# Two graph layers on eight cores: constants in one tensor, x in contiguous parts among the first adjacency tiles, bias block by block, first residual later

## Chip, cores and metric

The kernel runs on the 8 NeuronCores of one Trainium2 chip, each with the same program on its own share of the rows and without any exchange between cores. The metric is the device time in microseconds of the slowest core. Each core has its own copy of all inputs that it reads, in HBM.

## What is computed

Two layers of a graph network over 8192 nodes with 128 features. `adj` is an int32 matrix of zeros and ones.

```python
h = jnp.maximum(_layernorm(x, axis=-1), 0.0)
# layer 0
a = (adj == 1).astype(x.dtype)
deg = jnp.sum(a, axis=1, keepdims=True)
agg = jnp.einsum('ij,jf->if', a, h) / deg
x = x + (agg @ W0.T + b)
h = jnp.maximum(_layernorm(x, axis=-1), 0.0)
# layer 1
wh = h @ W1
e = wh @ a[:F_OUT, :] + (wh @ a[F_OUT:, :]).T
e = jnp.where(e > 0, e, ALPHA * e)
e = jnp.where(adj > 0, e, NEG_BIG)
attention = jax.nn.softmax(e, axis=-1)
x = x + jax.nn.elu(attention @ wh)
```

## The kernel before

**Tiling.** The 8192 rows are 16 blocks of 512 rows; a block is 4 tiles of 128 rows (`TJ`). The adjacency matrix comes as 256 tiles (`STEPS`) of 128 partitions x 2048 int32, 8 KB per partition, 1.049 MB each: 268 MB for every core, since each core computes layer 0 for all rows (layer 1 needs them all) and layer 1 only for its own two blocks. The tiles go through a ring of six buffers, `adj_in` (`ADJ_RING`). A step `g` is one tile.

**A step.** VectorE compares the tile with 1 and writes it as fp16 to `eq`, a ring of four (`equal`, line 625). TensorE multiplies `eq` by `h` in 16 matmuls of 128 x 257 (`aggregate`, line 858): columns 0 to 127 are the high half of the transformed features, 128 to 255 the low half, column 256 is ones and gives the degree. SyncE loads tile `g` when `eq` of tile `g - 6` is made (line 319); for steps of the core's own blocks ScalarE must also have read the tile (`gate`).

**The first part** (16 steps, `p = 0`) makes `h` on the way. For each of 16 chunks `c` of x: `statistics` (VectorE, line 558, two chunks at once, three groups ahead), `std` and `normalize` (ScalarE), `turn` (transposes on TensorE), `features` (ScalarE), `project` (TensorE, line 840), `high_half` (ScalarE), `low_half` (VectorE, line 612), and then `equal(c)` and, one chunk behind, `aggregate(0, c - 1)`. So in VectorE's queue a comparison stands behind the statistics and the low half of its round.

**Later parts.** The parts 1 to 12 are whole blocks of 16 steps, then nine shorter ones. While part `p` is aggregated, the results of part `p - 1` are finished at steps given by `phases(p)`: `residual` (VectorE, lines 651 to 665: degree, scale, eight multiply-adds onto x, statistics of the second layer norm) at step 1, the inverse deviation at step 2, the logits at step 3, and the spreading of the core's own logits at step 5. From part 4 on, attention units (`unpack`, `weights`, `attend`) are placed between the steps by `units_at`.

**Constants.** `w0t_s`, `w1_s`, `a_s` (two rows) and `b_s` are five tiles of 128 x 128 floats. The two rows of `a` and `b0` are spread over the partitions by the transfer itself. SyncE issues w0t first, then x in four pieces of 2, 2, 4 and 8 blocks, in runs of 2 KB per block and partition, then tile 0, then w1, a, a, b0, then tiles 1, 2 and so on. `square_w0` and `scale_w0` need w0t before the first `project`. `logit_weights` (VectorE, lines 597 to 602) reduces w1 with a, and spreads the result into `diag`; it stands behind the first part's last comparison. TensorE then sums `diag` (`spread_wa`) ahead of part 1.

**Bias.** GpSimd adds `b_s` to x in 16 instructions, one per block (line 350), when ScalarE has read all of x (`normed_made` 16), one after the other without a further wait. `residual(p)` waits for the addition of its block (`xb_made`). One subtraction over the core's own rows follows (line 354), which waits for layer norms of part 3 and is read at the end of the program.

## Time and profile before

| | us |
|---|---|
| three runs | 843.9, 845.95, 847.0 |
| median | 845.95 |
| span of the profiled execution, slowest core (6) | 839.3 |
| spans of the eight cores | 830.2 to 839.3 |

No time of its own is listed for the profiled execution beside its span; the three times stand 4.6 to 7.7 us above it. The span goes from the first to the last instruction of a core.

How to read it: times are of one execution. Busy time is that of instructions; a DMA share of 1.00 means that the core's 16 DMA engines had packets in work all the time, and GB/s is what they moved. In the lines of waits, what stands behind the arrow is what ended the wait.

### The profile page before, as it was taken

The numbers are of one execution on the slowest core, as the hardware profiler recorded it, in microseconds if no ns is written. First come the engines' busy times: TensorE is split into PE (matmuls) and PEld (weight loads), VectorE is DVE, ScalarE is ACT, GpSimd is POOL, SyncE is SP. The second block draws the span as 40 slices with busy tenths as digits, with TensorE's granted clock in tenths as the row PEclk, the third lists the DMA queues.
The fourth block names the chain that finished last, engine by engine and source line by source line (L and its number), as shares of the span: only waits on it lengthen the run. The fifth ranks groups of instructions, "written<-read, shape, count | busy, mean of one in ns | idle before, by whom it ended". The sixth has DMA issues, their size and how long they took to land.

```text
span 839.3 us, 13498 instructions; the slowest of 8 cores (830.2 to 839.3 us)
## 1 busy us (share of the span) xinstructions
PE 651.8 (78%) x5358; PEld 544.9 (65%) x5358; DVE 563.8 (67%) x1137; ACT 267.1 (32%) x465; POOL 29.0 (3%) x28
## 2 busy tenths in 40 slices
PE   3697686766769888797888878877776879877886
PEld 2586574544548777686776767766665758766675
DVE  5587947666776766666676666756656567667667
ACT  4484306969920301203030120301202031223354
POOL 0006400000010000000000000000000000000000
PEclk9899698999999999999999999999999999999999
DMA  8999999999999999999999999999999999999991
GB/s 253 269 341 316 316 334 348 338 344 341 312 346 345 343 333 340 341 347 331 343 339 347 337 336 341 344 333 342 346 339 332 346 344 332 335 344 340 332 343 45
DMA packets 40334, 274.35 MB, mean 327 GB/s; under 512 B 4304, under 2 KB 5328, under 8 KB 7632
## 3 DMA queue, kind: packets, MB, share of 16 engines
q1 hardware_dynamic: 40272, 273.50, 96.3%
q8 instruction: 42, 0.69, 0.3%
q14 instruction: 20, 0.16, 0.1%
HBM read 272.96 MB, written 0.52 MB: 326 GB/s over the span
## 4 chain that ended last, share of the span: by engine, by line
DMA 70%; DVE 14%; ACT 6%; PE 5%; issue 4%; SPq 1%; DVEq 0%; ACTq 0%
DMA adj_in<-in_adj 70%; DVE eq L625 7%; PE agg_ps L858 3%; DVE xs L656 3%; ACT gt L394 2%; DVE stats L662 1%; ACT y L426 1%; ACT L394 1%; PE side_ps L840 1%; ACT L436 0%; SPq L319 0%; DVE stats L558 0%; ACT normed L372 0%; PE strip_ps L832 0%; DVE scale_deg L652 0%
## 5 line engine op out<-in xcount | busy, mean ns | idle before, releaser
L858 PE MATMUL agg_ps<-h,eq 128*128 128x257 f16 x4096 | 514.3, 281 | 158.9 <-DVE eq L625 153.8
L858 PEld LDWEIGHTS agg_ps<-h,eq 128*128 128x128 f16 x4096 | 399.4, 100 | 260.7 <-DVE eq L625 183.3
L625 DVE TENSOR_SCALAR eq<-adj_in 128x2048 f16<-128x2048 int32 (+1 forms) x258 | 315.9, 1227 | 222.5 <-DMA adj_in<-in_adj 219.7
L405 ACT ACTIVATE agg_raw<-agg_ps 128x257 f32<-128x257 f32 x63 | 23.4, 385 | 346.1 <-PE agg_ps L858 344.7
L889 PE MATMUL strip_ps<-y,prob 128*128 128x129 f32 x1024 | 125.1, 275 | 2.6 <-DVE prob L729 1.5
L889 PEld LDWEIGHTS strip_ps<-y,prob 128*128 128x128 f32 x1024 | 119.6, 192 | 4.2 <-issue 1.8
L729 DVE SCALAR_TENSOR_TENSOR prob<-r_row,g_col,mask 128x1024 f32<-128x1024 f32 (+1 forms) x66 | 82.5, 1252 | 2.9 <-issue 0.7
L394 ACT ACTIVATE gt<-adj_in,cst 128x2048 uint8<-128x2048 int32 x32 | 62.5, 1995 | 32.0 <-DMA adj_in<-in_adj 31.9
L656 DVE SCALAR_TENSOR_TENSOR xs<-agg_raw,scale_deg,xs 128x128 f32<-128x128 f32 x126 | 40.8, 379 | 1.5
L417 ACT ACTIVATE rstd<-mean_var,cst 128x4 f32<-128x4 f32 (+2 forms) x22 | 6.5, 296 | 110.1 <-DVE mean_var L665 110.1
L426 ACT ACTIVATE y<-xs,shift,rstd 128x128 f32<-128x128 f32 x63 | 26.5, 484 | 22.7 <-DVE shift L568 22.6
L436 ACT ACT_TABLE_LOAD x22 | 28.2, 1283 | 1.4 <-DVE v_col L705 1.0
L350 POOL TENSOR_TENSOR xs<-xs,b_s 128x512 f32<-128x512 f32 x16 | 24.9, 1591 | 67.3 <-ACT normed L372 67.3
L417 ACT ACT_TABLE_LOAD x21 | 26.9, 1283 | 0.4
L372 ACT ACTIVATE normed<-xs,shift,rstd 128x128 f32<-128x128 f32 x64 | 26.2, 483 | 0.4 <-DVE shift L568 0.4
L633 DVE SCALAR_TENSOR_TENSOR gt<-gt 128x256 int32<-128x256 int32 x32 | 13.5, 422 | 11.9 <-ACT gt L394 11.9
L717 DVE TENSOR_SCALAR mask<-bits 128x256 int32<-128x256 int32 x64 | 18.2, 286 | 3.1 <-ACT r_row L462 3.1
L447 ACT ACTIVATE y<-y 128x128 f32<-128x128 f32 x60 | 19.5, 392 | 0.6
L705 DVE CUSTOM_DVE_ANT_0 junk<-y,wa_row 128x128 f32<-128x128 f32 x64 | 15.3, 287 | 6.4 <-ACT y L426 6.3
L558 DVE BATCH_NORM_STATS2 stats<-xs 128x6 f32<-128x128 f32 x64 | 13.1, 277 | 6.6 <-DMA xs<-in_x 6.6
L832 PE MATMUL strip_ps<-ident,normed 128*128 128x128 f32 x64 | 11.4, 307 | 5.9 <-ACT normed L372 5.9
L662 DVE BATCH_NORM_STATS2 stats<-xs 128x6 f32<-128x128 f32 x64 | 14.6, 282 | 0.8
(90 smaller groups left out, 196.0 us busy)
## 6 DMA issues: line engine op xcount, KB each, us to landing
adj_in<-in_adj SPq DMA_DIRECT2D x255, 1024.0 KB, 17.1
xs<-in_x SPq DMA_DIRECT2D x1, 2048.0 KB, 17.3
xs<-in_x SPq DMA_DIRECT2D x2, 512.0 KB, 6.1
xs<-in_x SPq DMA_DIRECT2D x1, 1024.0 KB, 10.2
adj_in<-in_adj SPq DMA_DIRECT2D x2, 512.0 KB, 14.0
out_rows<-adj_in SPq DMA_DIRECT2D x2, 192.0 KB, 1.9
a_s<-in_a SPq DMA_DIRECT2D x2, 64.0 KB, 16.5
out_rows<-adj_in SPq DMA_DIRECT2D x1, 128.0 KB, 2.0
```

Of the source, the lines that this page charges most:

```text
L350: nc.gpsimd.tensor_tensor(xs[:, e * TJ:(e + 1) * TJ, :], xs[:, e * TJ:(e + 1) * TJ, :], b_s[:].unsqueeze(1).broadcast_to([P, TJ, D]), ALU. ...
L372: last = nc.scalar.activation(normed[:, c % 2, k, :], xs[:, j, :], ACT.Identity, bias=shift[:, j:j + 1], scale=rstd[:, j:j + 1])
L394: nc.scalar.activation(gt[:, n % GT_RING].rearrange("p k f -> p (k f)"), adj_in[:, g % ADJ_RING], ACT.Sigmoid, bias=gate_bias, scale=GATE) ...
L405: nc.scalar.activation(agg_raw[:, k, :], agg_ps[:, bank_of(p, k), 0:HW], ACT.Copy).then_inc(agg_taken, 1)
L417: nc.scalar.activation(rstd[:, js[0]:js[-1] + 1], mean_var[:, js[0]:js[-1] + 1, 1], ACT.Sqrt, bias=eps).then_inc(std1_made, 1)
L426: last = nc.scalar.activation(y[:, y_of(j), 0:D], xs[:, j, :], ACT.Relu, bias=shift[:, j:j + 1], scale=rstd[:, j:j + 1])
L436: nc.scalar.activation(g_col[:, js[0]:js[-1] + 1], v_col[:, 0:len(js)], ACT.Exp, bias=g_bias, scale=1.0 - LEAK).then_inc(g_made, 1)
L625: nc.vector.tensor_scalar(eq[:, g % EQ_RING, part], adj_in[:, g % ADJ_RING, part], 1.0, None, ALU.is_equal).then_inc(eq_made, 1)
L656: last = nc.vector.scalar_tensor_tensor(out=xs[:, j, :], in0=sums[:, k, half * D:(half + 1) * D], scalar=scale_deg[:, k:k + 1], in1=xs[:, ...
L729: nc.vector.scalar_tensor_tensor(out=prob[:, slot, own], in0=r_row[:, own], scalar=g_col[:, n:n + 1], in1=mask[:, slot].rearrange("p b f - ...
L858: mm = nc.tensor.matmul(agg_ps[:, bank_of(p, i), 0:HW], eq[:, g % EQ_RING, k * width + i * P:k * width + (i + 1) * P], h[:, s * columns + ...
L889: mm = nc.tensor.matmul(strip_out(i), prob[:, n % PROB_RING, i * P:(i + 1) * P], y[:, y_of(n), :], start=(n == 0 and i % PER_BANK == 0), s ...
```

## The change

- The five constants come as one tensor, `in_par`, 128 x 5 x 128 floats, built on the host with a and b0 already spread over the partitions, and are loaded by one transfer into `par_s`; the five names are views of it.
- x is stored on the host as five parts of 2, 2, 4, 4 and 4 blocks, each contiguous and partition by partition, so that a partition's run is 4 or 8 KB. `x_loaded` has five semaphores.
- The order of the transfers is x0, constants, x1, x2, tiles 0 and 1, x3, tiles 2 and 3, x4, tiles 4, 5 and so on.
- `logit_weights` is split: the two reductions go ahead of the first part's loop, the rest (`spread_logit_weights`) stays where it was.
- GpSimd's additions from the third block on wait for the residual of the block two before.
- `phases(1)` is (3, 4, 5, 7): the first residual and what hangs on it move two steps later.

```diff
+X_PARTS = [2, 2, 4, 4, 4]
+X_CUTS = [2, 4, 8, 12]
...
-    X_PARTS = [2, 2, 4, 8]
+    X_BEFORE = {0: [2], 2: [3], 4: [4]}
...
     def phases(p):
+        if p == 1:
+            return 3, 4, 5, 7
         return (1, 2, 3, 5) if parts[p][1] > 1 else (1, 2, 3, 3)
...
+        par_s = sb("par_s", [P, 5, D], F32)
...
+        w0t_s, w1_s, a_s, b_s = par_s[:, 0, :], par_s[:, 1, :], par_s[:, 2:4, :], par_s[:, 4, :]
...
-            sp.dma_start(w0t_s[:], w0t).then_inc(w0_loaded, 16)
-            first = 0
-            for q, n in enumerate(X_PARTS):
-                sp.dma_start(xs[:, first * TJ:(first + n) * TJ, :].rearrange("p (c t) d -> p c (t d)", t=TJ),
-                             x[first:first + n].rearrange("c p t d -> p c (t d)")).then_inc(x_loaded[q], 16)
-                first += n
+            def load_x(q):
+
+                n = X_PARTS[q]
+                first = sum(X_PARTS[:q])
+                size = n * TJ * D
+                sp.dma_start(xs[:, first * TJ:(first + n) * TJ, :].rearrange("p t d -> p (t d)"),
+                             x[first * TJ * D * P:(first * TJ * D + size) * P].rearrange("(p f) -> p f", p=P)
+                             ).then_inc(x_loaded[q], 16)
+
+            load_x(0)
+            sp.dma_start(par_s[:].rearrange("p k f -> p (k f)"), par.rearrange("p k f -> p (k f)")).then_inc(par_loaded, 16)
+            load_x(1)
             for g in range(STEPS):
+                for q in X_BEFORE.get(g, []):
+                    load_x(q)
                 if g >= ADJ_RING:
...
-                if g == 0:
-                    sp.dma_start(w1_s[:], w1).then_inc(w1_loaded[0], 16)
-                    sp.dma_start(a_s[:, 0, :], a[0].partition_broadcast(P)).then_inc(w1_loaded[1], 16)
-                    sp.dma_start(a_s[:, 1, :], a[1].partition_broadcast(P)).then_inc(w1_loaded[2], 16)
-                    sp.dma_start(b_s[:], b0.partition_broadcast(P)).then_inc(b_loaded, 16)
...
-            pool.wait_ge(b_loaded, 16)
+            pool.wait_ge(par_loaded, 16)
             pool.wait_ge(normed_made, CHUNKS)
             for e in range(BLOCKS):
+                if e >= 2:
+                    pool.wait_ge(x1_made, 2 * (e - 1))
...
             def logit_weights():
 
-                for n in range(3):
-                    dve.wait_ge(w1_loaded[n], 16)
                 for k in range(2):
-                    link(nc.vector.tensor_tensor_reduce(junk[:, k, :], w1_s[:], a_s[:, k, :], 1.0, 0.0, ALU.mult, ALU.add,
-                                                        wa[:, k:k + 1]))
+                    last = nc.vector.tensor_tensor_reduce(junk[:, k, :], w1_s, a_s[:, k, :], 1.0, 0.0, ALU.mult, ALU.add,
+                                                          wa[:, k:k + 1])
+                link(last)
+
+            def spread_logit_weights():
+
                 dve.wait_ge(turned, CHUNKS)
...
             invert_std_of_x(2)
+            logit_weights()
             for c in range(CHUNKS):
...
                 equal(c)
-            logit_weights()
+            spread_logit_weights()
```

SyncE's queue from the start of the program, before. The names are the tiles in SBUF and the tensors in HBM (`w_s` is `w1_s`); the bracket is the semaphores waited for.

```order
L307 DMA w0t_s<-in_w0t 128x128
L310 DMA xs<-in_x 128x2x512 x2
L310 DMA xs<-in_x 128x4x512
L310 DMA xs<-in_x 128x8x512
L319 DMA adj_in<-in_adj 128x2048
L325 DMA w_s<-in_w 128x128
L326 DMA a_s<-in_a 128x128
L327 DMA a_s<-in_a 128x128
L328 DMA b_s<-in_b 128x128
L319 DMA adj_in<-in_adj 128x2048 x5
L319 DMA adj_in<-in_adj 128x2048 [waits eq_made] x32
L319 DMA adj_in<-in_adj 128x2048 [waits gt_made,eq_made] x217
```

And now:

```order
L312 DMA xs<-in_x 128x1024
L317 DMA par_s<-in_par 128x640
L312 DMA xs<-in_x 128x1024
L312 DMA xs<-in_x 128x2048
L327 DMA adj_in<-in_adj 128x2048 x2
L312 DMA xs<-in_x 128x2048
L327 DMA adj_in<-in_adj 128x2048 x2
L312 DMA xs<-in_x 128x2048
L327 DMA adj_in<-in_adj 128x2048 x2
L327 DMA adj_in<-in_adj 128x2048 [waits eq_made] x32
L327 DMA adj_in<-in_adj 128x2048 [waits gt_made,eq_made] x217
```

The constants moved from places one and six to nine into one place, and two pieces of x moved in between the tiles; from the seventh tile on the queue is as it was.

VectorE's queue around the start of part 1, before: `eq` rows are comparisons (the first is the last of the first part), `wa` and `normed` the logit weights and their spreading, `rdeg` to `mean_var` the first residual.

```order
L625 TENSOR_SCALAR eq<-adj_in 128x2048
L597 ISA junk,wa<-w_s,a_s 128x128
L597 ISA wa 128x1
L597 ISA junk,wa<-w_s,a_s 128x128
L597 ISA wa 128x1
L601 TENSOR_SCALAR normed<-ident,wa 128x128 x2
L602 TENSOR_TENSOR squares<-wa 128x1
L625 TENSOR_SCALAR eq<-adj_in 128x2048 x2
L651 RECIPROCAL rdeg<-agg_raw 128x4
L652 TENSOR_SCALAR scale_deg<-rdeg,hw_scale 128x4
L656 SCALAR_TENSOR_TENSOR xs<-agg_raw,scale_deg,xs 128x128 x8
L662 BN_STATS stats<-xs 128x6 x4
```

And now:

```order
L632 TENSOR_SCALAR eq<-adj_in 128x2048
L608 TENSOR_SCALAR normed<-ident,wa 128x128 x2
L609 TENSOR_TENSOR squares<-wa 128x1
L632 TENSOR_SCALAR eq<-adj_in 128x2048 x4
L658 RECIPROCAL rdeg<-agg_raw 128x4
L659 TENSOR_SCALAR scale_deg<-rdeg,hw_scale 128x4
L663 SCALAR_TENSOR_TENSOR xs<-agg_raw,scale_deg,xs 128x128 x8
L669 BN_STATS stats<-xs 128x6 x4
L672 BN_AGGR mean_var<-stats 128x2 x4
L632 TENSOR_SCALAR eq<-adj_in 128x2048
```

The two reductions into `wa` left this place, and the first residual stands behind four comparisons of part 1 instead of two.

On GpSimd, 14 of the 16 additions wait for `x1_made`, which the residual two blocks back raises.

## Rows read from the trace of the kernel before

**Rows 1.** The page of core 6: span, busy time, and the comparison (line 625).
```profile
span 839.3 us, 13498 instructions; the slowest of 8 cores (830.2 to 839.3 us)
...
PE 651.8 (78%) x5358; PEld 544.9 (65%) x5358; DVE 563.8 (67%) x1137; ACT 267.1 (32%) x465; POOL 29.0 (3%) x28
...
L625 DVE TENSOR_SCALAR eq<-adj_in 128x2048 f16<-128x2048 int32 (+1 forms) x258 | 315.9, 1227 | 222.5 <-DMA adj_in<-in_adj 219.7
```

**Rows 2.** Spans and clocks of the cores: cores 6 and 7.
```profile
core 6: 839.3 us, clock 0.969
core 7: 833.1 us, clock 0.957
```

**Rows 3.** Windows, core 6: us, busy time (instructions) by engine, PEclk, DMA share, GB/s.
```profile
0.00:5.00 5.00, 0.00 (x0) 0.00 (x0) 0.00 (x0) 0.00 (x0) 1.25 (x11) 1.00 0.44 59
5.00:9.00 4.00, 0.00 (x0) 0.00 (x0) 2.41 (x18) 0.04 (x1) 0.00 (x0) 1.00 1.04 345
9.00:12.00 3.00, 0.56 (x2) 0.50 (x2) 1.44 (x10) 2.57 (x6) 0.00 (x0) 1.00 0.96 229
12.00:21.00 9.00, 6.16 (x28) 5.03 (x28) 7.56 (x53) 7.43 (x20) 0.00 (x0) 1.00 0.97 328
21.00:27.00 6.00, 3.81 (x32) 3.28 (x32) 1.83 (x2) 2.97 (x8) 0.00 (x0) 1.00 0.71 79
...
65.00:75.00 10.00, 9.70 (x88) 8.83 (x86) 6.89 (x7) 5.82 (x13) 5.69 (x4) 1.00 0.99 302
...
95.00:105.00 10.00, 7.02 (x49) 5.54 (x50) 9.44 (x28) 5.94 (x13) 0.00 (x0) 0.68 0.87 287
...
108.00:814.00 706.00, 560.51 (x4663) 467.06 (x4660) 464.92 (x859) 202.04 (x315) 2.92 (x1) 0.98 1.00 339
```

**Rows 4.** Windows of core 7, same columns.
```profile
21.00:27.00 6.00, 4.39 (x24) 3.47 (x25) 1.83 (x2) 2.56 (x7) 0.00 (x0) 0.74 0.88 247
...
95.00:105.00 10.00, 10.00 (x74) 8.03 (x73) 8.03 (x14) 4.69 (x9) 0.00 (x0) 0.80 0.97 362
```

**Rows 5.** Windows, 95 to 105 us: first core 2, then core 3.
```profile
95.00:105.00 10.00, 10.00 (x74) 8.03 (x73) 8.03 (x14) 4.49 (x9) 0.00 (x0) 0.80 0.98 384
...
95.00:105.00 10.00, 6.56 (x45) 5.18 (x46) 9.44 (x30) 5.49 (x13) 0.00 (x0) 0.67 0.64 198
```

**Rows 6.** Timeline of SyncE: start, duration in us, line, out<-in, count.
```profile
0.72 0.39 SPq L307 DMA_DIRECT2D w0t_s<-in_w0t  x1
1.16 2.12 SPq L310 DMA_DIRECT2D xs<-in_x  x4
3.33 3.72 SPq L319 DMA_DIRECT2D adj_in<-in_adj  x1
7.10 0.94 SPq L325 DMA_DIRECT2D w_s<-in_w  x1
```

**Rows 7.** Timeline of VectorE, same columns, idle before in brackets.
```profile
22.48 1.23 DVE L625 TENSOR_SCALAR eq<-adj_in 128x2048 f16<-128x2048 int32 x1 [2.27 <-DMA adj_in<-in_adj]
...
30.94 1.23 DVE L625 TENSOR_SCALAR eq<-adj_in 128x2048 f16<-128x2048 int32 x1 [6.63 <-DMA adj_in<-in_adj]
...
46.01 1.64 DVE L558 BATCH_NORM_STATS2 stats<-xs 128x6 f32<-128x128 f32 x8
...
74.02 2.31 DVE L625 TENSOR_SCALAR eq<-adj_in 128x2048 f16<-128x2048 int32 x1
...
78.46 1.35 DVE L597 CUSTOM_DVE_ANT_0 junk<-w_s,a_s 128x128 f32<-128x128 f32 x1
...
89.19 6.30 DVE L656 SCALAR_TENSOR_TENSOR xs<-agg_raw,scale_deg,xs 128x128 f32<-128x128 f32 x8
...
96.73 1.19 DVE L625 TENSOR_SCALAR eq<-adj_in 128x2048 f16<-128x2048 int32 x1
...
107.44 1.23 DVE L625 TENSOR_SCALAR eq<-adj_in 128x2048 f16<-128x2048 int32 x1 [0.90 <-DMA adj_in<-in_adj]
```

**Rows 8.** Timeline of GpSimd: the bias additions.
```profile
69.31 24.86 POOL L350 TENSOR_TENSOR xs<-xs,b_s 128x512 f32<-128x512 f32 x16 [67.29 <-ACT normed L372]
```

More of the change, by code:

```diff
@@ L43, with two_layer_gnn @@
 I32 = mybir.dt.int32
-def two_layer_gnn(nc, x, adj, w0t, b0, w1, a, out):
-    D = x.shape[3]
-    TJ = x.shape[2]
+def two_layer_gnn(nc, x, adj, par, out):
+    D = par.shape[2]
+    TJ = x.shape[0] // (BLOCKS * P * D)
     STEPS = adj.shape[0]
@@ L222, in tiles_in @@
             return bank[:, 0:(hi - lo) * D].rearrange("p (t f) -> p t f", f=D)
-        w0_loaded = sem("w0_loaded")
-        w1_loaded = [sem(f"w1_loaded{n}") for n in range(3)]
-        b_loaded = sem("b_loaded")
+        par_loaded = sem("par_loaded")
         x_loaded = [sem(f"x_loaded{q}") for q in range(len(X_PARTS))]
@@ L346, in _ @@
             nc.gpsimd.memset(h[:, :, 2 * D:HW], 1.0).then_inc(fills_made, 1)
[L347 removed]
+            pool.wait_ge(par_loaded, 16)
             pool.wait_ge(normed_made, CHUNKS)
             for e in range(BLOCKS):
+                if e >= 2:
+                    pool.wait_ge(x1_made, 2 * (e - 1))
                 nc.gpsimd.tensor_tensor(xs[:, e * TJ:(e + 1) * TJ, :], xs[:, e * TJ:(e + 1) * TJ, :],
[L351 removed]
+                                        b_s.unsqueeze(1).broadcast_to([P, TJ, D]), ALU.add).then_inc(xb_made, 1)
             own = xs[:, OWN_TILE0:OWN_TILE0 + OWN_TILES, :]
@@ L581, in square_w0 @@
             def square_w0():
-                dve.wait_ge(w0_loaded, 16)
-                nc.vector.tensor_tensor_reduce(junk[:, 0, :], w0t_s[:], w0t_s[:], 1.0, 0.0, ALU.mult, ALU.add,
+                dve.wait_ge(par_loaded, 16)
+                nc.vector.tensor_tensor_reduce(junk[:, 0, :], w0t_s, w0t_s, 1.0, 0.0, ALU.mult, ALU.add,
                                                squares[:, 0:1]).then_inc(square_made, 1)
@@ L911, in project_own @@
                 for i in range(lo, hi):
-                    nc.tensor.matmul(strip_out(i)[:, 0:D], own_feat[:, i, :], w1_s[:], start=(i == lo), stop=False,
+                    nc.tensor.matmul(strip_out(i)[:, 0:D], own_feat[:, i, :], w1_s, start=(i == lo), stop=False,
                                      skip_group_check=True)
@@ L926, in project_late @@
                 pe.wait_ge(late_feat_made, k + 1)
-                nc.tensor.matmul(late_proj, late_feat[:], w1_s[:], start=True, stop=True).then_inc(late_projected, 1)
+                nc.tensor.matmul(late_proj, late_feat[:], w1_s, start=True, stop=True).then_inc(late_projected, 1)
             pe.wait_ge(ident_made, 1)
@@ L984 @@
     shared = {
-        "in_w0t": np.ascontiguousarray(L0_gnn_W.T),
-        "in_b0": np.ascontiguousarray(L0_gnn_b),
-        "in_w1": np.ascontiguousarray(L1_gnn_W),
-        "in_a": np.ascontiguousarray(L1_gnn_a).reshape(2, d),
+        "in_par": np.ascontiguousarray(np.stack(
+            [L0_gnn_W.T, L1_gnn_W, *(np.broadcast_to(v, (P, d)) for v in (*L1_gnn_a.reshape(2, d), L0_gnn_b))], axis=1)),
     }
@@ L1002 @@
             ordered[b] = np.concatenate(parts)
-        in_maps.append({"in_x": np.ascontiguousarray(rows[order]),
+        parts = np.split(rows[order].transpose(1, 0, 2, 3), X_CUTS, axis=1)
+        in_maps.append({"in_x": np.concatenate([part.reshape(-1) for part in parts]),
                         "in_adj": ordered.reshape(BLOCKS * BLOCKS, P, tj * blk), **shared})
     nc = bacc.Bacc("TRN2", target_bir_lowering=False, num_devices=1, dynamic_dma_scratch_size=2048)
-    arrays = {k: in_maps[0][k] for k in ("in_x", "in_adj", "in_w0t", "in_b0", "in_w1", "in_a")}
+    arrays = {k: in_maps[0][k] for k in ("in_x", "in_adj", "in_par")}
     args = [nc.dram_tensor(k, v.shape, mybir.dt.from_np(v.dtype), kind="ExternalInput").ap() for k, v in arrays.items()]
```

7 lines of the change are left out of this document (1 added, 6 removed).

## The prediction

> **What bounds the kernel now.** Start with the page and its cores. The profiled execution has a span of 839.3 us on core 6, the slowest; the three runs timed gave 843.9 to 847.0 us, median 845.95. The profiled execution's own time is not listed apart, so I keep the distance of 6.65 us between its span and the median as fixed (start and end of a launch, which the change leaves alone). In the page the reader is to see that TensorE is busy 78% and VectorE 67% of the span, and that the comparison of line 625, the first consumer of every adjacency tile, waited 219.7 us for DMA [rows 1]. The kernel is a stream of 268 MB of int32 adjacency; everything else is hidden under it as long as the stream never pauses. So the question for any edit here is not what it costs an engine but whether the stream loses bytes.
>
> Then the windows. From 108 to 814 us core 6 receives 339 GB/s, with its DMA engines busy all the time (share 1.00) [rows 3]. One tile is 1.049 MB, so it takes 3.1 us at that rate. I use 339 as full rate and turn each weaker window into lost time, length x (1 - rate/339). For core 6 [rows 3]: 0 to 5 us, 59 GB/s, 4.1 us lost; 9 to 12 us, 229, 1.0 lost; 21 to 27 us, 79, 4.6 lost; 65 to 75 us, 302, 1.1 lost; 95 to 105 us, 287, 1.5 lost. With 0.3 for 12 to 21 us that is 12.6 us. After 108 us nothing is lost until the last tiles.
>
> What are these holes? The timeline of SyncE gives the order of issue [rows 6]: w0t, four pieces of x, the first adjacency tile, then w1, and behind it the two rows of a and b0, then the other tiles. The bytes ahead of w1 are 0.07 + 4.19 + 1.05 = 5.31 MB. Rate times length of the first four windows is 0.30 + 1.38 + 0.69 + 2.95 = 5.32 MB by 21 us [rows 3]: the hole of 21 to 27 us begins just where w1, a and b0 stand in the queue. They are 0.26 MB and would need 0.8 us at full rate; the window moved 0.47 MB in 6 us. On VectorE the second comparison starts at 30.94 us, 8.5 us after the first at 22.48, and had waited 6.63 us for its tile [rows 7]. The hole of 95 to 105 us is another kind. At 74.02 us a comparison takes 2.31 us where it takes 1.23 otherwise; GpSimd's 16 bias additions run just then, 24.86 us in one row from 69.31 us [rows 7, 8]. Under them VectorE makes the logit weights (from 78.46 us, 1.35 us for the first of two), the two spread columns, two comparisons and the first residual (6.30 us for eight instructions of 128 elements) [rows 7]. Tile 18 is compared at 96.73 us. Tile 25 is the next to be waited for, at 107.44 us; seven tiles earlier is 85.8 us, so tile 18 was compared some 11 us after it lay there. A ring of six tiles covers about five of 3.1 us less the delay of a transfer, and that is where the stream runs thin.
>
> **The change part by part.**
>
> (1) Constants in one tensor. Five transfers of 0.07 MB become one of 0.33 MB with 2560 bytes per partition, issued second. The bytes are the same. On core 6 it removes the hole of 4.6 us, in which those bytes' own 0.8 us are already counted as received. Cover if the price is wrong: none, every microsecond here is on the path, since the stream is continuous behind it. Bounds: 0, if the low rate belongs to this moment of the program and not to these transfers, and 4.6 us.
>
> The other core of the pair says something about this. In the same window core 7 got 247 GB/s and lost 1.6 us [rows 4]. And in 95 to 105 us core 2 got 384 GB/s while core 3 got 198 [rows 5]: a core's rate rises over 339 when its neighbour's falls. If 678 GB/s belong to a pair, what counts is the mean loss of the pair, here (4.6 + 1.6)/2 = 3.1 us, plus what the skew between the two costs at the end: core 6 ends 6.2 us after core 7 [rows 2], and for those last microseconds streams without a partner. With no skew both would end about half of that earlier, 0 to 3.1 us. So the edit is worth 3.1 to 6.2 us by pairs and up to 4.6 us by core 6 alone.
>
> The Trainium skill states this sharing (page HBM Reference, section Specifications): the two cores of a domain share its bandwidth, and one streaming alone measures well above its share. The 384 beside 198 agrees. The same skill (page DMA: Bandwidth & Descriptors, section Measured) gives 0.95 us for 64 KB, which would make the four small transfers 3.8 us and this edit an estimated 3.0 us; core 6 shows more, core 7 less.
>
> (2) x stored contiguously per part, five parts instead of four, in the order x0, constants, x1, x2, two tiles, x3, two tiles, x4. Packets grow from 2 KB to 4 and 8 KB. Windows full of 2 KB packets are not visibly slower (12 to 21 us: 328 GB/s [rows 3]), so the gain is between 0 and (1 - 328/339) x 12 = 0.4 us; I take 0.2. The hole of 9 to 12 us, 1.0 us, stands at the change from the third piece of x to the fourth, while SyncE issues the small transfers [rows 6]; 0 to 1.0, I take 0.5. The 64 KB ahead of x go behind it, and that may bring the first statistics forward by a few tenths (w0t's issue took 0.39 us), not the stream.
>
> What does the new order delay? Bytes up to x2's end rise from 2.16 to 2.42 MB, 0.8 us, which can put off the first comparison by as much and nothing else. The first tile's end falls from 5.31 to 3.47 MB, so it lands some 5.4 us earlier, at about 17 us, before VectorE can use it. x3 is complete at 5.6 MB, x4 at 8.7 MB; with the 4.1 us of the start that is about 21 and 30 us. x3 is read in the third round, after the second comparison; x4 in the seventh, where the statistics started at 46.01 us [rows 7] and will some 7 us earlier, near 39 us. Those readers stand in VectorE's queue ahead of the comparisons, so a late one would hold back the release of tiles; but the lag would have to grow by more than ten microseconds before the stream feels it. I cost it at 0.
>
> (3) Logit weights ahead of the loop: two reductions of 1.35 us or less each where they stand now, under GpSimd [rows 7], so at most 2.7 us, and less without it. They go before the first `h` and delay it by that, hidden because all six tiles of the ring are issued by then and the stream has work until about 34 us. The order shows them between the third inversion and the fourth statistics. Cost 0.
>
> (4) Without the break from 23.8 to 30.9 us the second comparison follows the first at once; VectorE and TensorE reach the end of the first part some 6 to 7 us earlier (the 8.5 us between the two comparisons become about 2). The stream itself is 4.6 us earlier, so the lag behind it does not grow.
>
> (5) Bias additions one block at a time, first residual two steps later. Two additions remain behind the first part, 14 wait for the residual two blocks back. Each is 24.86 / 16 = 1.6 us on average and can lengthen a comparison by about 1.1 us (2.31 against 1.23). Nothing is queued behind them on GpSimd but the subtraction at the end, long before its reader. The hole of 95 to 105 us goes: 1.5 us on core 6, (1.5 - 0.7)/2 = 0.4 for the pair, as core 7 had 362 GB/s [rows 4]. The hole of 65 to 75 us comes with the first additions, but nothing shows that they made it; 0 to 1.1 us, I take 0.5. On the other side 14 additions are now spread over the program. At the residual of each block VectorE then runs at most 1 to 2 us longer, against a slack of five tiles; cost 0.
>
> **Sum.** By core 6 alone: 4.6 + 1.5 + 0.5 + 0.5 + 0.2 = 7.3 us. By pairs: 3.1 + 0.4 + 0.5 + 0.5 + 0.2 = 4.7 us, plus 0 to 3.1 for the skew, in the middle 6.2 us. I take 6.8 us, nearer to neither. The span goes from 839.3 to 832.5 us, the time from 845.95 to 839.1 us. The smallest sum, everything doubtful at 0, is 3.5 us (842.4); the largest, all holes but the first 5 us gone, is the 12.6 - 4.1 = 8.5 us of core 6 (837.5).
>
> **The rivals.**
>
> A. The hole stays. 21 to 27 us is where the start meets the neighbour's start, and the contiguous constants run just as slowly, at another place. For it: core 7's hole is a third of core 6's with the same transfers. Against: the byte count puts the hole exactly at w1. Then only the later terms remain, 1.5 to 2.5 us: 844 us.
>
> B. The pair's rate rules, and the skew stays or comes from elsewhere. Then 3.5 to 4.7 us: 841.3 to 842.4 us. For it: 384 beside 198 [rows 5]. Against: core 7 did not rise above 247 while core 6 was at 79 [rows 4], so bytes were really lost there.
>
> C. The additions leave a hole per block. In the changed kernel each of 14 stands beside a residual; if a block's lag reached the ring's depth as it does once now, each would cost the 1.5 us of 95 to 105 us: 14 x 1.5 = 21 us, less the 6.8 gained, 860 us, slower. It decides from about 13 us of lag (five tiles less 2 to 3 us for a transfer). Against: the lag of 11 us took sixteen additions in a row and the logit weights; one addition is a tenth of it, and VectorE waits 219.7 us for DMA.
>
> D. The change is hidden anyway: x in between the tiles makes statistics late and a hole opens near 40 us in place of the one filled, 3 to 6 us. About 845 us. Against: the byte count above, x4 nine microseconds ahead of its reader.
>
> **How the numbers follow.** Forecast (837 to 841.7) 0.66; A 0.10; B 0.12; C 0.06; D 0.06. A measurement of this kernel can tell about 0.5% (4.2 us) from no change. Faster by more: the forecast's and a small part of B, 0.68. Within: A, most of B, most of D, 0.25. Slower: C and a rest of D, 0.07. For eight times in ten I need the forecast, B and a part of A; upwards 843.8, downwards 835.5 us, since the pairs' sum with every hole and all skew gone is 3.1 + 0.4 + 1.1 + 1.0 + 0.4 + 3.1 = 9.1 us (836.8) and the three runs lie within 2.1 us of their median.
>
> **What would show it.** In the changed kernel: no window near 20 us under 300 GB/s on any core (A wrong); the second comparison within 3 us of the first; the first part's last comparison near 70 us; windows of 95 to 105 us at 330 GB/s or more (step 5); cores of one pair ending within 3 us of one another (skew); an unchanged 339 GB/s afterwards (C wrong). The prediction fails if the long stretch's rate is not 339, which no edit here touches: 1% of it is 7 us, as much as the whole gain.

## Result and profile after

| | before | after |
|---|---|---|
| median of 20 runs each, us | 845.39 | 841.31 |
| lowest and highest, us | 843.0 to 847.0 | 839.28 to 845.72 |
| ratio, 95% interval | | 0.9958 [0.9947, 0.9970] |
| predicted | | 839.1 (835.5 to 843.8) |

The change is faster by 0.42% [0.30, 0.53], 3.6 us of 845.4. The time forecast lies in its range, but the forecast gain was 6.8 us, and with 0.42% the change falls just inside the half per cent that I had called no change and given 0.25.

One number first, because it misled the reading of before. In all runs of the changed kernel the time stands 1.74 to 1.83 us above the span of the slowest core, and in a second trace of the kernel before it is 1.8 us too (843.92 and 842.1). So the page of before, with its 839.3 us, shows an execution of about 841.1 us, below all 20 runs timed. The 6.65 us that I had put outside the span are 1.8 us there and 4.9 us (845.95 - 841.1) of an unusually quick execution. The page after (slowest core 1, 839.3 us) is an ordinary one. Two pages of equal span thus hide a real difference, and part of what follows rests on second traces.

From the page of the changed kernel, its head and its rows of engines and of groups, against [rows 1]: the wait of the comparison for DMA grew from 219.7 to 230.8 us, VectorE lost 11 us of work, and a GpSimd addition takes 1263 ns where it took 1591.

```profile
span 839.3 us, 13493 instructions; the slowest of 8 cores (833.7 to 839.3 us)
...
PE 653.0 (78%) x5358; PEld 544.6 (65%) x5358; DVE 552.4 (66%) x1137; ACT 267.3 (32%) x465; POOL 25.4 (3%) x28
...
L632 DVE TENSOR_SCALAR eq<-adj_in 128x2048 f16<-128x2048 int32 (+1 forms) x258 | 315.0, 1221 | 236.1 <-DMA adj_in<-in_adj 230.8
...
L355 POOL TENSOR_TENSOR xs<-xs,par_s 128x512 f32<-128x512 f32 x16 | 20.2, 1263 | 690.8 <-DVE xs L663 630.1
```

Windows of core 6 of the changed kernel, the columns of [rows 3] (us, busy time and instructions of PE, PEld, DVE, ACT, POOL, granted clock, DMA share, GB/s):

```profile
0.00:5.00 5.00, 0.00 (x0) 0.00 (x0) 0.00 (x0) 0.00 (x0) 1.25 (x11) 1.00 0.55 142
5.00:9.00 4.00, 0.56 (x2) 0.50 (x2) 2.58 (x18) 1.33 (x2) 0.00 (x0) 1.00 0.95 278
9.00:12.00 3.00, 0.58 (x3) 0.58 (x4) 2.61 (x20) 2.01 (x7) 0.00 (x0) 1.00 1.03 295
...
21.00:27.00 6.00, 5.94 (x48) 5.40 (x49) 5.51 (x23) 4.51 (x13) 0.00 (x0) 1.00 0.99 335
65.00:75.00 10.00, 8.85 (x79) 7.71 (x78) 7.03 (x10) 2.77 (x5) 2.50 (x2) 1.00 1.00 348
95.00:105.00 10.00, 7.22 (x62) 5.52 (x59) 3.74 (x4) 1.64 (x3) 0.00 (x0) 1.00 1.00 341
188.00:228.00 40.00, 27.43 (x214) 20.91 (x212) 26.69 (x56) 35.55 (x30) 0.00 (x0) 0.96 0.99 321
108.00:814.00 706.00, 561.52 (x4594) 465.72 (x4592) 464.49 (x858) 202.14 (x315) 20.41 (x14) 0.96 1.00 337
```

And of core 7, against [rows 4]:

```profile
21.00:27.00 6.00, 6.00 (x54) 5.40 (x53) 5.67 (x22) 4.90 (x13) 0.00 (x0) 1.00 1.01 332
...
95.00:105.00 10.00, 5.83 (x50) 4.41 (x48) 3.68 (x3) 0.00 (x0) 0.00 (x0) 1.00 0.98 338
188.00:228.00 40.00, 30.37 (x226) 23.23 (x226) 27.85 (x54) 33.62 (x29) 0.00 (x0) 0.91 0.99 327
```

The holes are gone: 79 GB/s became 335 and 247 became 332 in 21 to 27 us, 302 became 348 in 65 to 75 us, 287 became 341 in 95 to 105 us. VectorE's timeline on core 1 shows the same, against [rows 7]: the second comparison starts 2.2 us after the first instead of 8.5, the last of the first part is at 70.53 us instead of 77, the eight instructions of the first residual take 2.31 us instead of 6.30, and with the first comparisons of part 1 VectorE already waits for tiles again. In the mean of the eight cores the last comparison of the first part came at 75.4 us before (two traces) and at 70.5 us after, 4.9 us earlier: the 6.6 us between 77.17 and 70.53 are those of a core with a deep hole.

```profile
19.84 1.22 DVE L632 TENSOR_SCALAR eq<-adj_in 128x2048 f16<-128x2048 int32 x1
...
22.04 1.22 DVE L632 TENSOR_SCALAR eq<-adj_in 128x2048 f16<-128x2048 int32 x1
...
70.53 1.22 DVE L632 TENSOR_SCALAR eq<-adj_in 128x2048 f16<-128x2048 int32 x1
...
73.16 1.23 DVE L632 TENSOR_SCALAR eq<-adj_in 128x2048 f16<-128x2048 int32 x1 [0.95 <-DMA adj_in<-in_adj]
...
79.57 1.23 DVE L632 TENSOR_SCALAR eq<-adj_in 128x2048 f16<-128x2048 int32 x1 [2.24 <-DMA adj_in<-in_adj]
...
83.99 2.31 DVE L663 SCALAR_TENSOR_TENSOR xs<-agg_raw,scale_deg,xs 128x128 f32<-128x128 f32 x8
```

GpSimd on the same core: two additions at the end of the first part, then one per block.

```profile
62.67 2.51 POOL L355 TENSOR_TENSOR xs<-xs,par_s 128x512 f32<-128x512 f32 x2 [60.65 <-ACT normed L377]
86.39 1.26 POOL L355 TENSOR_TENSOR xs<-xs,par_s 128x512 f32<-128x512 f32 x1 [21.21 <-DVE xs L663]
131.31 1.26 POOL L355 TENSOR_TENSOR xs<-xs,par_s 128x512 f32<-128x512 f32 x1 [43.66 <-DVE xs L663]
```

Yet the stretch from 108 to 814 us reads 337 GB/s where [rows 3] had 339, on all eight cores 336 to 338 against 339 to 340. Over 706 us that is 4 us. Did the change cost the stream its rate, or was this the luck of two executions?

### The profile page after: what moved, and what is told of

It is laid out like the page before. It is cut to its first block, busy times and chain, and to the rows that moved or that the text cites. A ratio compares the mean times of both kernels' runs of the same rounds, so it can differ in the third digit from the quotient of the medians.

```text
span 839.3 us, 13493 instructions; the slowest of 8 cores (833.7 to 839.3 us)
## 1 busy us (share of the span) xinstructions
PE 653.0 (78%) x5358; PEld 544.6 (65%) x5358; DVE 552.4 (66%) x1137; ACT 267.3 (32%) x465; POOL 25.4 (3%) x28
## 4 chain that ended last, share of the span: by engine, by line
DMA 77%; DVE 10%; ACT 5%; PE 4%; issue 2%; SPq 1%; DVEq 0%; ACTq 0%
DMA adj_in<-in_adj 77%; DVE eq L632 7%; PE agg_ps L866 3%; ACT gt L399 2%; DVE xs L663 2%; ACT L399 1%; DVE stats L669 1%; ACT L441 0%; PE side_ps L848 0%; ACT y L431 0%; PE strip_ps L840 0%; SPq L327 0%; PE strip_ps L897 0%; ACT y L452 0%; PE strip_ps L848 0%
## 5 line engine op out<-in xcount | busy, mean ns | idle before, releaser
L632 DVE TENSOR_SCALAR eq<-adj_in 128x2048 f16<-128x2048 int32 (+1 forms) x258 | 315.0, 1221 | 236.1 <-DMA adj_in<-in_adj 230.8
L355 POOL TENSOR_TENSOR xs<-xs,par_s 128x512 f32<-128x512 f32 x16 | 20.2, 1263 | 690.8 <-DVE xs L663 630.1
L663 DVE SCALAR_TENSOR_TENSOR xs<-agg_raw,scale_deg,xs 128x128 f32<-128x128 f32 x126 | 36.8, 348 | 1.5
L431 ACT ACTIVATE y<-xs,shift,rstd 128x128 f32<-128x128 f32 x63 | 26.5, 485 | 24.5 <-DVE shift L573 24.5
## 6 DMA issues: line engine op xcount, KB each, us to landing
adj_in<-in_adj SPq DMA_DIRECT2D x255, 1024.0 KB, 17.4
```

Of the source, the lines that this page charges most:

```text
L431: last = nc.scalar.activation(y[:, y_of(j), 0:D], xs[:, j, :], ACT.Relu, bias=shift[:, j:j + 1], scale=rstd[:, j:j + 1])
L632: nc.vector.tensor_scalar(eq[:, g % EQ_RING, part], adj_in[:, g % ADJ_RING, part], 1.0, None, ALU.is_equal).then_inc(eq_made, 1)
L663: last = nc.vector.scalar_tensor_tensor(out=xs[:, j, :], in0=sums[:, k, half * D:(half + 1) * D], scalar=scale_deg[:, k:k + 1], in1=xs[:, ...
```

## Experiments

Runs of one group ran on the same chip and share its runs of the kernel before (median 842.37 us in the first group, 841.97 in the second, 840.42 in the third). Ratios are to them, with 95% intervals. "Mean core" is the span averaged over the eight cores and all runs.

### Second traces, and the change in halves

**Before again.** No edit.

> The kernel before, unchanged, for a second trace of it. In every run of the changed kernel the time stood 1.74 to 1.83 us above the span of its slowest core, while the profiled execution of the kernel before has a span of 839.3 us and its 20 runs a median of 845.39. Theory 1 (the page before shows an execution some 4 us quicker than usual, the changed kernel's an ordinary one): time 845.4, span about 843.6, and a second trace has its 108 to 814 us at 337 to 338 GB/s instead of 339 to 340. Theory 2 (the page is typical, and the change lowered the rate of the long stretch from 339 to 337 GB/s, giving back some 4 us of what the start gained): the second trace shows 339 to 340 GB/s again on all eight cores.

Measured: 842.27 us, ratio 1.0 [0.9988, 1.0013].

Windows of core 7 in this trace, columns as above:

```profile
21.00:27.00 6.00, 3.68 (x20) 2.54 (x20) 1.83 (x2) 2.80 (x7) 0.00 (x0) 0.74 0.84 208
...
95.00:105.00 10.00, 8.29 (x50) 6.26 (x51) 8.70 (x23) 6.28 (x13) 0.00 (x0) 0.66 0.69 227
188.00:228.00 40.00, 29.93 (x223) 23.12 (x224) 28.84 (x66) 39.10 (x34) 0.00 (x0) 0.91 1.00 331
108.00:814.00 706.00, 569.36 (x4674) 473.39 (x4672) 466.15 (x861) 202.85 (x318) 2.93 (x1) 0.96 1.00 339
```

**After again.** No edit.

> The changed kernel, unchanged, for a second trace. Ratio to the kernel before 0.9958 if nothing has moved. Theory 1: its 108 to 814 us again near 337 GB/s, as the kernel before in its second trace. Theory 2: 337 here and 339 to 340 there.

Measured: 838.33 us, ratio 0.9954 [0.9938, 0.9970]. The same windows of core 7, to be read beside the fence above:

```profile
21.00:27.00 6.00, 6.00 (x55) 5.42 (x52) 5.75 (x22) 4.88 (x13) 0.00 (x0) 1.00 0.99 350
...
95.00:105.00 10.00, 6.54 (x56) 5.01 (x55) 3.68 (x3) 0.18 (x1) 0.00 (x0) 1.00 1.00 323
188.00:228.00 40.00, 28.74 (x226) 22.40 (x226) 27.45 (x51) 33.36 (x29) 0.00 (x0) 0.96 1.00 332
108.00:814.00 706.00, 563.92 (x4657) 470.02 (x4655) 469.37 (x870) 204.74 (x322) 20.42 (x14) 0.97 1.00 338
```

Before again has 338 to 339 GB/s over its cores, after again 337 to 338. Neither theory comes out clean: the kernel before has no lower rate in its longer execution, as theory 1 wanted, but most of the 2 GB/s between the first two pages is not there in the second two either. The earlier page was quick, and a small difference of rate remains possible. The mean core went from 837.0 to 833.7 us, the slowest from 840.8 to 836.6 (29 and 5 runs).

**Loads only.** The changed kernel with both edits of the pacing undone.

```diff
-        if p == 1:
-            return 3, 4, 5, 7
...
-                if e >= 2:
-                    pool.wait_ge(x1_made, 2 * (e - 1))
```

> The changed kernel with the bias additions all in a row and the first residual at step 1 again; constants, x and the logit reductions as changed. By my prediction's sum the loads carry 4.6 of the 6.8 us and the pacing 1.5 to 2. Theory 1: about two thirds of the gain, 842.5 to 843.5 us beside 845.4, with a hole near 85 to 100 us where VectorE works beside GpSimd. Rival (the pacing is what gives rate back in the long stretch, 14 additions beside the stream): at least the changed kernel's gain, 839 to 841.5 us, and 339 GB/s in the long stretch.

Measured: 839.12 us, ratio 0.9961 [0.9946, 0.9976]. Core 6 has no hole in 21 to 27 us (351 GB/s). The one of 95 to 105 us is still there, with all 16 additions in a row: 317 GB/s on core 6, and 313 in the mean of the eight cores, where the changed kernel has 330 and the kernel before 311.

```profile
95.00:105.00 10.00, 10.00 (x92) 8.73 (x90) 6.09 (x6) 2.62 (x6) 0.00 (x0) 1.00 0.98 317
```

**Pacing only.** The kernel before with the lines that the run above took out.

> The kernel before with only the paced additions and the first residual at step 3 of part 1. Theory 1: the hole of 95 to 105 us goes, 0.5 to 1.5 us faster than before, 844 to 845 us; the hole of 21 to 27 us stays. Rival (pacing costs in the long stretch): 846 to 849 us with 337 GB/s there.

Measured: 841.52 us, ratio 0.9986 [0.9972, 1.0000]. Windows of core 6: the start's hole stays, the later one is gone.

```profile
21.00:27.00 6.00, 4.07 (x34) 3.28 (x32) 1.83 (x2) 3.83 (x9) 0.00 (x0) 1.00 0.94 240
...
95.00:105.00 10.00, 6.82 (x59) 5.26 (x57) 3.68 (x3) 2.94 (x7) 0.00 (x0) 1.00 1.00 340
```

0.9961 x 0.9986 = 0.9947, and both together gave 0.9954: within their intervals the halves add up, 3.3 us for the loads and 1.2 us for the pacing. The interval of the second touches 1, so the pacing's share in the time is not clear of zero. That pacing costs rate in the long stretch, as the rivals of these two runs had it, would have made e4 slower than before; it is not.

### What the loads are worth, part by part

**Constants only.** The kernel before with one tensor and one transfer in w0t's place.

```diff
-            sp.dma_start(w0t_s[:], w0t).then_inc(w0_loaded, 16)
+            sp.dma_start(par_s[:].rearrange("p k f -> p (k f)"), par.rearrange("p k f -> p (k f)")).then_inc(par_loaded, 16)
...
-                if g == 0:
-                    sp.dma_start(w1_s[:], w1).then_inc(w1_loaded[0], 16)
-                    sp.dma_start(a_s[:, 0, :], a[0].partition_broadcast(P)).then_inc(w1_loaded[1], 16)
-                    sp.dma_start(a_s[:, 1, :], a[1].partition_broadcast(P)).then_inc(w1_loaded[2], 16)
-                    sp.dma_start(b_s[:], b0.partition_broadcast(P)).then_inc(b_loaded, 16)
```

> The kernel before with the five constants in one tensor, loaded where w0t was; x, bias, residual and logit weights as before. Theory 1 (the hole of 21 to 27 us is the four small transfers): it is gone on all cores, 7 MB have come some 3 us earlier in the mean, and the time is 2.5 to 3.3 us under before, nearly all that the loads gave together (0.9961). Rival A of the prediction (the hole belongs to the moment): a hole of several microseconds near 20 us remains and the ratio is 0.998 to 1.0.

Measured: 840.13 us, ratio 0.9975 [0.9962, 0.9988], 2.1 us. Windows of core 6:

```profile
5.00:9.00 4.00, 0.00 (x0) 0.00 (x0) 2.07 (x15) 0.00 (x0) 0.00 (x0) 1.00 0.99 292
9.00:12.00 3.00, 0.56 (x2) 0.50 (x2) 1.44 (x12) 2.28 (x5) 0.00 (x0) 1.00 0.95 252
21.00:27.00 6.00, 3.79 (x21) 2.60 (x21) 2.84 (x3) 3.03 (x8) 0.00 (x0) 0.78 1.00 336
```

The hole of 21 to 27 us is gone, so rival A falls; the weak window of 9 to 12 us stays (252), while in the changed kernel it reads 295. But there the window ahead of it reads 278 where it has 292 here, so x in contiguous parts mostly shifts bytes between the two: in the mean of the eight cores 5.3 MB have come after 20.0 us here and after 19.8 us with the contiguous parts (e3). The window of 65 to 75 us stays weak without the start's hole, on core 6 and on all eight cores (315 to 326 GB/s):

```profile
65.00:75.00 10.00, 8.86 (x77) 7.50 (x76) 9.08 (x9) 3.04 (x7) 10.00 (x7) 1.00 1.01 324
```

The constants alone gave 2.1 us and the loads together 3.3 us (on another chip). The 1.2 us between them, for x in its new parts and places and the logit weights ahead of the loop, are within the two intervals, and no run takes them apart.

**Spread on the host.** The kernel before, its five transfers in place, with a and b0 stored 128 times.

```diff
-                    sp.dma_start(a_s[:, 0, :], a[0].partition_broadcast(P)).then_inc(w1_loaded[1], 16)
-                    sp.dma_start(a_s[:, 1, :], a[1].partition_broadcast(P)).then_inc(w1_loaded[2], 16)
-                    sp.dma_start(b_s[:], b0.partition_broadcast(P)).then_inc(b_loaded, 16)
+                    sp.dma_start(a_s[:, 0, :], a[0]).then_inc(w1_loaded[1], 16)
+                    sp.dma_start(a_s[:, 1, :], a[1]).then_inc(w1_loaded[2], 16)
+                    sp.dma_start(b_s[:], b0).then_inc(b_loaded, 16)
```

> The kernel before, its five separate transfers in their old places, but a and b0 already spread over the partitions on the host, so that no two partitions read the same 512 bytes. Theory 1a (the many reads of one row are slow): the hole of 21 to 27 us shrinks to that of w1 alone, about a third or less, and most of e6's gain is here. Theory 1b (rows of 512 bytes are slow as such): the hole stays as it was and so does the time.

Measured: 840.34 us, ratio 0.9975 [0.9964, 0.9987], also 2.1 us. Windows of core 6, where [rows 3] had 79 and 302 GB/s:

```profile
21.00:27.00 6.00, 4.25 (x35) 3.42 (x35) 3.31 (x5) 4.00 (x10) 0.00 (x0) 1.00 1.00 336
65.00:75.00 10.00, 8.15 (x69) 6.64 (x66) 9.18 (x10) 3.24 (x7) 10.00 (x7) 1.00 1.01 330
```

This is the clearest run of the study. The same number of transfers with the same rows of 512 bytes has no hole (312 to 339 GB/s on the eight cores); the packets of 512 bytes are as many in both traces (640 on core 6), and only the 128 reads of one and the same row made it. And the weak window of 65 to 75 us reads 342 in the mean of the eight cores (310 and 331 in the two traces of before) with all 16 additions in place (10.00 us of GpSimd in it), so the additions had not made it. Nor is it the start's hole alone, since it stays without that hole in the constants-only run (320); what makes it stays open.

**All of x first.** The changed kernel with x3 and x4 ahead of tile 0.

```diff
-    X_BEFORE = {0: [2], 2: [3], 4: [4]}
+    X_BEFORE = {0: [2, 3, 4]}
```

> The changed kernel with all of x ahead of the first adjacency tile (x3 and x4 no longer between the tiles). My prediction gave this step no time of its own. Expected: the first comparison waits for its tile and starts at about 23 us instead of 20, GB/s by window as in the changed kernel, and the time within 0.5 us of it, ratio 0.995 to 0.996. Rival (the interleaving keeps the lag short enough that the stream does not thin out later): 1 us or more slower than the changed kernel, with a weaker window between 60 and 110 us.

Measured: 837.95 us, ratio 0.9955 [0.9938, 0.9973]: as the changed kernel. Putting x between the tiles is worth nothing in time, though TensorE stands idle for half of 21 to 27 us without it (window of core 6):

```profile
21.00:27.00 6.00, 2.93 (x14) 2.10 (x15) 3.58 (x7) 1.63 (x5) 0.00 (x0) 0.59 0.99 335
```

### What the pacing is worth

**Paced, first residual early.** The changed kernel with the first residual at step 1.

```diff
-        if p == 1:
-            return 3, 4, 5, 7
```

> The changed kernel with the first residual at step 1 again; additions paced. It takes apart e4's two halves. Theory: the residual's place is worth nothing once the additions are out of its way, since VectorE then needs 2.3 us for it instead of 6.3 and has caught up with the stream; ratio as the changed kernel, within 0.5 us, no hole at 95 to 105 us. Rival: part of the hole comes back (310 GB/s or less), 0.5 to 1 us slower than the changed kernel.

Measured: 836.49 us, ratio 0.9951 [0.9934, 0.9968]. The residual of 2.31 us, at 76.12 us, leaves no hole; core 6, VectorE's timeline and then the window:

```profile
76.12 2.31 DVE L661 SCALAR_TENSOR_TENSOR xs<-agg_raw,scale_deg,xs 128x128 f32<-128x128 f32 x8
```

```profile
95.00:105.00 10.00, 5.81 (x50) 4.37 (x48) 3.68 (x3) 0.00 (x0) 0.00 (x0) 1.00 0.99 333
```

So the later residual is worth nothing. What closes the hole of 95 to 105 us is that GpSimd's additions no longer stand in one row beside VectorE's work. They need not be out of the window: with one addition per step of part 1 (the run "Additions early" below) it holds four of them and has no hole, core 6:

```profile
95.00:105.00 10.00, 8.22 (x71) 6.49 (x69) 5.82 (x6) 4.34 (x8) 5.94 (x4) 1.00 1.00 331
```

### Where the rest of the lead goes

The records of the DMA packets show when a number of bytes had come. Mean of the eight cores, us from the first instruction:

```
                          7 MB   40 MB   80 MB   268 MB
before                    29.1   128.7   246.4   799.4
before again (e1)         27.9   129.6   247.8   802.6
pacing only (e4)          28.4   126.5   246.3   800.7
spread on host (e7)       25.9   126.1   244.2   798.7
constants only (e6)       25.0   124.6   242.9   798.1
loads only (e3)           24.9   123.8   242.4   796.7
after                     25.0   122.5   243.2   799.2
after again (e2)          24.9   122.4   241.3   795.9
x first (e8)              24.8   122.1   241.8   796.7
residual early (e10)      24.9   122.2   241.4   794.4
additions early (e9)      24.8   121.9   242.5   795.5
ring of 7 (e5)            24.8   122.3   240.3   795.4
ring 7, additions early   24.8   122.0   239.6   793.6
ring of 7, before (e11)   28.3   126.5   243.7   797.4
```

By the means of the two traces that each of the two kernels has, the changed kernel leads by 28.5 - 25.0 = 3.5 us after 7 MB (the start), by 129.2 - 122.5 = 6.7 after 40 MB (the start and both later holes), by 247.1 - 242.3 = 4.8 after 80 MB and by 801.0 - 797.6 = 3.4 after 268 MB. Some 2 us go between 40 and 80 MB, where ScalarE gates each tile of the core's own blocks and makes norms and row factors besides, and the stream thins out near 190 to 220 us. The six traces with paced or early additions and six buffers take 118.9 to 120.7 us for these 40 MB, the five with additions in a row 117.7 to 118.6 us. I made three runs on this.

**Ring of seven.** The changed kernel.

```diff
-    ADJ_RING, EQ_RING, GT_RING, PROB_RING, Y_RING = 6, 4, 2, 2, 4
+    ADJ_RING, EQ_RING, GT_RING, PROB_RING, Y_RING = 7, 4, 2, 2, 4
```

> The changed kernel with seven adjacency buffers instead of six. In the traces so far the mean core of the changed kernel leads the one of before by 6.4 us after 40 MB, but by 4.5 us after 80 MB: the stream has a hole near 190 to 230 us (part 3, where ScalarE gates every tile and also makes norms, factors and row factors), and it is deeper in the changed kernel, with both cores of a pair starving at once. Theory 1 (what is given back there is a lag longer than the ring): a seventh buffer holds 3.1 us more, the windows of 188 to 228 us come back from about 320 to 335 GB/s or more, and the time falls by 1 to 2 us under the changed kernel, ratio to before 0.993 to 0.994. Rival (the gain is lost in the long stretch, to the pair's rate): the hole fills, but the time stays within 0.5 us of the changed kernel, ratio 0.9954.

Measured: 837.27 us, ratio 0.9943 [0.9925, 0.9960]. The time is between the two expectations, and the interval holds both. The hole fills, window of core 6:

```profile
188.00:228.00 40.00, 30.29 (x226) 23.11 (x226) 27.55 (x52) 33.85 (x29) 0.00 (x0) 0.91 1.00 337
```

**Additions early.** The changed kernel, additions one per step of part 1.

```diff
-                    pool.wait_ge(x1_made, 2 * (e - 1))
+                    pool.wait_ge(eq_made, CHUNKS + e - 1)
```

> The changed kernel, but additions 3 to 16 go one per step of part 1 (each waits for the comparison of the step before) instead of one per block: GpSimd is done by about 120 us. Lead of the mean core over before so far: without pacing (e3) 5.1 us after 40 MB and 4.5 after 80; with pacing (changed kernel) 6.4 and 4.5. Theory 1 (pacing's gain is lost in part 3 to the ring's depth, whoever runs beside it): as the changed kernel, ratio 0.9945 to 0.996, hole of 188 to 228 us unchanged. Theory 2 (the additions beside the residuals of parts 2 and 3 lengthen the lag there): the hole there shrinks to e3's, and the time is 1 us or so under the changed kernel, 0.994.

Measured: 837.08 us, ratio 0.9962 [0.9943, 0.9980]. The 40 MB take 120.6 us with no addition anywhere in them, so theory 2 falls: GpSimd beside the residuals is not what deepens this hole.

**Ring of seven, before.** The same edit on the kernel before.

> The kernel before with seven adjacency buffers. The seventh adds 3.1 us of slack: the hole of 95 to 105 us (lag 11 us) should close as it does in the changed kernel, and that of 188 to 228 us too; that of 21 to 27 us stays. Theory (both later holes are lag against ring depth): 1.5 to 2.5 us faster than before, ratio 0.997 to 0.998. Rival (the ring does not matter, GpSimd's additions do): holes as before, ratio 1.0.

Measured: 840.58 us, ratio 1.0007 [0.9993, 1.0021]. A miss: the time gains nothing. In its trace the ring does what it should, the start's hole stays and those behind it close (the one of 65 to 75 us excepted). Windows of core 6:

```profile
21.00:27.00 6.00, 3.94 (x32) 3.28 (x32) 1.83 (x2) 4.30 (x10) 0.00 (x0) 1.00 0.93 254
65.00:75.00 10.00, 8.86 (x78) 7.50 (x76) 8.86 (x9) 3.04 (x7) 10.00 (x7) 1.00 1.01 300
95.00:105.00 10.00, 10.00 (x78) 8.17 (x77) 8.00 (x14) 4.33 (x8) 0.00 (x0) 0.84 1.00 365
188.00:228.00 40.00, 28.97 (x215) 22.01 (x212) 27.46 (x60) 36.52 (x32) 0.00 (x0) 0.91 0.99 335
```

**Ring of seven with additions early.** Both edits on the changed kernel.

> The changed kernel with seven buffers and the additions in part 1: the version that should be the fastest of all. Windows of 188 to 228 us at 335 GB/s or more; ratio 0.9935 to 0.9945, that is 0.5 to 1.5 us under the changed kernel. If it is only equal to e5 (0.9943), the place of the additions is worth nothing once the ring is deep enough.

Measured: 837.30 us, ratio 0.9964 [0.9949, 0.9978], also a miss, no faster than the changed kernel, although no other trace has its 80 MB so early.

A deeper ring thus fills the holes of 95 to 105 and 188 to 228 us, and the time does not show it, on either kernel. The table above counts bytes, and with a seventh buffer bytes can be ahead while the work is not: one more tile is under way, and a tile takes 20.5 us from issue to landing where it took 17.4 (the first line of the changed kernel, the second with seven buffers, e5).

```profile
adj_in<-in_adj SPq DMA_DIRECT2D x255, 1024.0 KB, 17.4
adj_in<-in_adj SPq DMA_DIRECT2D x255, 1024.0 KB, 20.5
```

The comparisons are the better clock. In the mean of the eight cores the 71st starts at 240.4 us with seven buffers and early additions (e12) and at 241.7 with six and the same additions (e9), but the 201st at 647.6 and 647.1: in these two traces the lead is gone by then. On the kernel before, the 201st starts at 650.6 with seven buffers (e11) and at 650.0 and 652.7 in its two traces with six. From the last comparison to the end it is 14 to 15 us in every trace, so what the comparisons have lost the time has lost. By this clock the changed kernel leads the one before by 4.5 us at the 71st comparison and by 2.0 at the 201st (means of two traces each), less than the bytes say. These are rough figures: the two traces of the changed kernel differ by 3.8 us there (651.3 and 647.5), and e9 and e12 have one trace each. What takes the rest of the lead, no run shows.

A hole is also not wholly lost where the cores of a pair share. In the kernel before, core 6 was at 301 GB/s in 208 to 218 us while core 7 was at 369; in the changed kernel, where the pair is in step, both are at 306 to 309. The windows of 208 to 218 us, in turn of core 6 and core 7 of the kernel before and of core 6 and core 7 of the changed one:

```profile
208.00:218.00 10.00, 6.28 (x54) 4.79 (x52) 7.40 (x12) 9.99 (x7) 0.00 (x0) 1.00 0.87 301
```

```profile
208.00:218.00 10.00, 10.00 (x77) 8.12 (x76) 9.79 (x17) 10.00 (x6) 0.00 (x0) 0.83 0.98 369
```

```profile
208.00:218.00 10.00, 10.00 (x81) 8.15 (x79) 7.53 (x13) 8.87 (x5) 0.00 (x0) 0.90 1.00 306
```

```profile
208.00:218.00 10.00, 10.00 (x91) 8.48 (x88) 7.76 (x14) 9.03 (x6) 0.00 (x0) 1.00 0.98 309
```

Holes that one core of a pair has alone are partly the other's gain, and holes that both have at once are not. That fits a lead that shrinks when the pairs come into step, but no run changed the step of a pair alone, so it stays a candidate. The rule of the Trainium skill that the two cores of an HBM domain share its bandwidth (page HBM Reference, section Specifications) agrees with 369 beside 301, as with 384 beside 198 in [rows 5].

## Why the prediction was right, and where it was not

- **The stream bounds the kernel, and its holes are the start's small transfers and VectorE beside GpSimd.** Right for the holes of 21 to 27 and 95 to 105 us. The loads alone give 3.3 us (e3), the pacing alone 1.2 us (e4).
- **(1) Constants, 3.1 to 6.2 us by pairs, up to 4.6 by core 6.** After 7 MB the mean core leads by 3.5 us: the pair's mean loss of 3.1 was the nearer price, core 6's 4.6 was one core's share of it. But of these 3.5 us, which the constants alone bring as well (e6, 7 MB at 25.0 us), only 2.1 us [1.0, 3.2] reached the time, so in the sum the term was too large by either price. Which of the transfers' traits made the hole I had left open; e7, whose mean core has its 7 MB at 25.9 us, says that 2.6 of the 3.5 us are the reading of one row 128 times; the other 0.9 goes with the number, the size and the place of the five transfers, which no run takes apart. Rival A (0.10) is out.
- **(2) x contiguous, 0.2 + 0.5 us.** Too large in the stream: 5.3 MB have come only 0.2 us earlier (e3 19.8 us, e6 20.0 us). The window of 9 to 12 us got faster and the one ahead slower. The transfers among the tiles cost nothing, as forecast, and gain nothing (e8).
- **(3) Logit weights ahead of the loop at no cost.** Not separated by a run. The window of 21 to 27 us reads 335 GB/s with these weights in place, so nothing of them reaches the stream there, and ahead of the loop a reduction takes 0.28 us (core 1, 16.18 us) where it took 1.35 us beside GpSimd.
- **(4) First part earlier.** Right, 4.9 us in the mean of the cores for the 6 to 7 us of core 6.
- **(5) Pacing, 1.5 or 0.4 us, and 0.5 for 65 to 75 us.** 1.2 us [0, 2.4], which fits either size. The hole of 95 to 105 us was priced for the pair at 0.4 us; in the mean of the eight cores it reads 311 GB/s in the first trace of before and 251 in the second, 0.8 and 2.6 us. The 0.5 was put down to the additions, and e7 shows that window healthy with all of them in it. And the later residual, half of the edit, is worth nothing (e10). Rival C (0.06), a hole at each block, did not come: VectorE's additional time per block is not seen, and an addition alone takes 1.26 us. Nor did rival D (0.06), a hole near 40 us: 27 to 65 us reads 338 GB/s in the mean of the cores.
- **Skew.** Cores of one pair differ by 3.8 us in the mean before and by 2.3 after, and the slowest core gained 4.2 us where the mean core gained 3.4 (e2). So some 0.8 us come this way, of the 0 to 3.1 allowed. At 7 MB the cores lie 4 us apart before (25.9 to 30.1, e1) and 0.7 after (24.5 to 25.2, e2): the start's hole had made the skew there. Not all of it at the end, though: without the hole (e7) the cores of a pair still end 3.6 us apart, against 4.2 before on the same chip. And the sign that they end within 3 us of one another failed for three of the four pairs of the page after (4.9, 0.9, 4.8 and 3.4 us).
- **Sum.** The failed step is a sentence of the reading on which the sum rests, "After 108 us nothing is lost until the last tiles". It was true of before only in the average of 706 us: core 6 reads 325 GB/s in 188 to 228 us there, 1.7 us lost by the prediction's own measure. And I took it to hold after the change, where that stretch reads 321.

```profile
188.00:228.00 40.00, 27.57 (x213) 20.75 (x214) 29.52 (x71) 37.83 (x32) 0.00 (x0) 0.96 0.97 325
```

Up to 40 MB the bytes give 6.7 us, and after 268 MB 3.4 of them are left. That the 6.7 stand so close to my 6.8 is partly luck: a mean over cores has no skew in it and is to be held against the 4.7 us by pairs, and it came out larger because the hole of 95 to 105 us was deeper in the second trace than the pair of the page had it. I costed (5) "cover" only against the slack of the ring and never asked what a stream that is 6 us earlier meets at 190 us. The prediction's last sentence named the right danger, the rate of the long stretch, and priced it well (1% of it is 7 us), but said that no edit here touches it. Rival B (3.5 to 4.7 us, 0.12), in which only the pair's mean counts, comes nearest to the 3.6 us measured.

- **The base.** 6.65 us around the span was wrong, 1.8 is right. The sum was made of differences, so it did not move, but the 12.6 us of holes on the page's core 6 were those of a core with an unusually deep start.

Open: what makes the weak window of 65 to 75 us; why 2 us go between 40 and 80 MB in a ring of six whenever the hole of 95 to 105 us is gone; and what takes a further 2.5 us of the comparisons' lead (1.4 by the bytes) between 80 MB and the end, or whether it is scatter (executions of one kernel differ by as much). The second and third groups have no trace of the kernel before from their own chips to be read against.
